# Moving VectorE's residual sum between the two reciprocals of the attention scaling

## The diff under test

A list names items 0, 2 and 3. The residual sum of the first norm becomes a function of its own; in these items `attend` calls it between its two reciprocals, and the first norm then begins with the statistics. Elsewhere, and where no attention is scaled, the order stays.

```diff
--- before.py
+++ after.py
@@ -57,6 +57,7 @@
 DOWN_AT = {0: (-2, 2), 2: (-2, 3), 3: (-2, 4), 4: (-1, 0), 6: (-1, 1)}
 VALUE_AT = {1: (0, 2), 4: (0, 3), 5: (0, 4), 6: (1, 0), 7: (1, 1)}
 UP_AT = {1: 0, 2: 1, 3: 2, 5: 3, 6: 4, 7: 5}
+SUM_FIRST = (0, 2, 3)
 RESIDUAL_AT = {1: (0, 1), 4: (2,), 6: (3, 4)}
 POOL_SHIFT = (1, 4, 5, 6, 7)
 
@@ -275,6 +276,14 @@
 
         def embedded(s, j):
             return j + 1 if s == 0 else NTL + s
+
+        def summed_first(s, j):
+
+            for i in SUM_FIRST:
+                lag, tile = PROJECT_AT[i]
+                if tile == j:
+                    return 0 <= G * (s - lag) + i - 3 < G * STEPS
+            return False
 
         def turn_bank(which, j):
             return 2 if which == "n" and j < 3 else 3
@@ -1847,12 +1856,17 @@
                 V.tensor_tensor(sc[:, k, :, :], sc[:, k, :, :], mx[:, k, :].unsqueeze(2).broadcast_to([TXT, NH, TXT]),
                                 ALU.subtract).then_inc(shifted_dve.sem, 1)
 
-            def first_norm(s, j):
-                m, l, k = tile_rows(j), s // GROUPS, (NTL * s + j) % 2
+            def first_sum(s, j):
+                m = tile_rows(j)
                 need(dve, pj_ps, s, j + 1)
                 need(dve, hb_ok, s, j + 1)
                 need(dve, u1_ok, s, j)
                 V.tensor_tensor(r1[0:m, :], bank[7][0:m, 0:D], hb[0:m, j, :], ALU.add).then_inc(r1_ok.sem, 1)
+
+            def first_norm(s, j):
+                m, l, k = tile_rows(j), s // GROUPS, (NTL * s + j) % 2
+                if not summed_first(s, j):
+                    first_sum(s, j)
                 need(dve, r1_ok, s, j + 1)
                 V.bn_stats(st1[0:m, :], r1[0:m, :]).then_inc(st1_ok.sem, 1)
                 need(dve, st1_ok, s, j + 1)
@@ -1900,6 +1914,12 @@
                 need(dve, pv_ps, 0, n + 1)
                 need(dve, aT_sb, 0, n)
                 V.reciprocal(rden[:, 0:TXT], pe_out[:, 2 * TXT:3 * TXT]).then_inc(rden_ok.sem, 1)
+                step = (n + 3) % G
+                if step in SUM_FIRST:
+                    lag, j = PROJECT_AT[step]
+                    project = (n + 3) // G + lag
+                    if is_group(project):
+                        first_sum(project, j)
                 V.reciprocal(rden[64:128, TXT:2 * TXT], pe_out[0:64, TXT:2 * TXT]).then_inc(rden_ok.sem, 1)
                 need(dve, rden_ok, 0, 2 * n + 2)
                 need(dve, pj_ps, s - 1, min(NTL, ((i + 1) * TXT - 1) // 128 + 1))
```

## The program it belongs to

```python
w = jnp.einsum('bhqd,bhkd->bhqk', q, k) * scale
w = w * causal + -10000.0 * (1.0 - causal)
w = w + ext_mask
p = jax.nn.softmax(w, axis=-1)
a = jnp.einsum('bhqk,bhkd->bhqd', p, v)
a = a.transpose(0, 2, 1, 3).reshape(B, S, D)
a = a @ c_proj_w[i] + c_proj_b[i]
n = layernorm(h + a, ln1_w[i], ln1_b[i])
m = gelu(n @ c_fc_w[i] + c_fc_b[i]) @ mlp_proj_w[i] + mlp_proj_b[i]
h = layernorm(n + m, ln2_w[i], ln2_b[i])
```

## Where the time went without the edit

| | |
|---|---|
| median of three runs | 1932.43 us (1928.85 to 1933.06) |
| profiled execution: time, span | 1930.59 us, 1928.8 us |
| granted TensorE clock, mean | 0.982 of full |
| TensorE (PE) busy | 1812.8 us, 94% |
| VectorE (DVE) busy | 1458.5 us, 76% |
| ScalarE (ACT) busy | 1333.9 us, 69% |
| GpSimd (POOL) busy | 1344.5 us, 70% |
| chain that ended last | PE 64%, DVE 17%, issue 10% |

### Its profile

How to read it: one execution, slowest core, us unless ns; L and a number is a source line. 1 busy time by engine, 2 the same in 40 slices (tenths; PEclk the granted TensorE clock), 3 DMA queues, 4 the chain that set the end, 5 groups by cost and what they waited for, 6 DMA issues and landing times.

```text
span 1928.8 us, 66079 instructions
## 1 busy us (share of the span) xinstructions
PE 1812.8 (94%) x24670; PEld 1352.1 (70%) x24670; DVE 1458.5 (76%) x3742; ACT 1333.9 (69%) x3003; POOL 1344.5 (70%) x1766
## 2 busy tenths in 40 slices
PE   5799999999999999999999999968899999999988
PEld 3677777777777777777777777735566666666666
DVE  4788888888888888888888887646666656665642
ACT  2487778777887777877777776136676767677752
POOL 6788888888888888888888887625555545554443
PEclk8799999999999999999999999989999999999989
DMA  7100000200002000020000010357656655565520
GB/s 238 44 28 17 19 18 20 73 17 19 17 20 74 17 20 19 17 74 18 19 20 17 17 31 27 122 159 198 172 149 154 163 148 151 153 164 148 140 61 17
DMA packets 114854, 144.57 MB, mean 75 GB/s; under 512 B 10033, under 2 KB 102475, under 8 KB 110145
## 3 DMA queue, kind: packets, MB, share of 16 engines
q1 hardware_dynamic: 113342, 137.89, 25.9%
q0 software_dynamic: 1200, 2.46, 0.4%
HBM read 66.88 MB, written 54.51 MB: 63 GB/s over the span
## 4 chain that ended last, share of the span: by engine, by line
PE 64%; DVE 17%; issue 10%; POOL 4%; ACT 3%; DMA 2%; SPq 2%; DVEq 0%; POOLq 0%; ACTq 0%
PE bank L1240 11%; PE bank L1317 6%; PE bank L1631 4%; PE bank L1149 4%; PE bank L1320 4%; DVE rden L1903 3%; DVE rden L1902 3%; PE bank L1159 3%; PE bank L1620 2%; DVE ej L2043 2%; PE bank L1571 2%; PE bank L1639 2%; PE bank L1523 2%; PE bank L1355 2%; PE bank L1623 2%
## 5 line engine op out<-in xcount | busy, mean ns | idle before, releaser
L681 POOL TENSOR_TENSOR sc_all<-sc_all,ext_all 77x924 f32<-77x924 f32 x160 | 316.5, 1978 | 28.8 <-DVE sc_all L1837 21.3
L936 ACT ACTIVATE pv_all<-bank 77x462 f32<-77x462 f32 x320 | 159.0, 548 | 165.5 <-PE bank L1159 164.8
L1240 PE MATMUL bank<-wc,gel 128*128 128x192 f32 (+1 forms) x1200 | 219.3, 333 | 25.8 <-DVE r L1855 22.2
L1837 DVE TENSOR_TENSOR sc_all<-bank,cst 77x924 f32<-77x924 f32 x160 | 178.3, 1114 | 70.8 <-PE bank L1149 68.8
L1015 ACT ACTIVATE ej<-ej,mn 128x159 f32<-128x159 f32 x480 | 198.3, 418 | 45.3 <-DVE mn L2043 45.1
L1240 PEld LDWEIGHTS bank<-wc,gel 128*128 128x128 f32 (+1 forms) x1200 | 192.5, 186 | 43.1 <-issue 38.8
L686 POOL TENSOR_TENSOR sc_all<-sc_all,mx 77x924 f32<-77x924 f32 x100 | 173.0, 1730 | 32.4 <-DVE mx L1842 32.3
L1842 DVE TENSOR_REDUCE mx<-sc_all 77x12 f32<-77x924 f32 x160 | 176.1, 1101 | 6.0 <-POOL sc_all L681 5.9
L1159 PEld LDWEIGHTS bank<-cst,sc_all 77*77 77x77 f32 x1920 | 158.4, 150 | 15.1 <-issue 9.9
L1159 PE MATMUL bank<-cst,sc_all 77*77 77x77 f32 x1920 | 161.3, 234 | 7.2 <-DVE sc_all L1837 7.1
L930 ACT ACTIVATE sc_all<-sc_all 77x924 f32<-77x924 f32 x160 | 156.0, 975 | 1.3
(11 more groups left out here) (191 smaller groups left out, 4904.9 us busy)
## 6 DMA issues: line engine op xcount, KB each, us to landing
pos_in<-pos_scratch SPq DMA_DIRECT2D x32, 954.0 KB, 5.6
pos_scratch<-pv_all SPq DMA_DIRECT2D x64, 285.0 KB, 4.6
pos_scratch<-pos_odd SPq DMA_DIRECT2D x64, 285.0 KB, 4.4
pv_all<-v_out SPq DMA_DIRECT2D x80, 115.5 KB
pos_scratch<-at_all SPq DMA_DIRECT2D x64, 142.5 KB, 3.4
pos_in<-pos_scratch SPq DMA_DIRECT2D x32, 238.5 KB, 6.0
row<-in_rows SPq DMA_DIRECT2D x5, 672.0 KB, 5.2
pat<-in_patches SPq DMA_DIRECT2D x21, 153.0 KB
```

What stands on the lines that cost most here:

```text
L681: nc.gpsimd.tensor_tensor(sc[:, k, :, :], sc[:, k, :, :], e.broadcast_to([TXT, NH, TXT]), ALU.add).then_inc(biased.sem, 1)
L1240: last = mm(bank[7][0:m, 0:D], gel[:, c, cols], wc2[:, l % 2, c * D:(c + 1) * D], start=(c == 0), stop=(c == MH - 1))
L1837: V.tensor_tensor(dst, src, msk, ALU.mult).then_inc(masked.sem, 1)
```

## Measured

New time over old: 0.9959, so close to no change.

The changed kernel takes 1922.05 us (median of 6 runs, 1919.77 to 1925.22), the kernel before 1930.3 us on the same chip (6 runs, 1928.85 to 1933.06): ratio 0.9959, 95% interval 0.9946 to 0.9971, 8.25 us less. The profiled execution of the changed kernel took 1925.22 us (span 1923.4 us), the slowest of its six, so the medians carry the size.

A forecast was written before the change was run, and what follows sets the result against it. In the three items with both norms, TensorE and VectorE were taken to bind together. VectorE's 6 us and TensorE's 2 to 3 us made 8.5 us off 1932.4 us, about 1924 us, range 1915 to 1932 us.

The forecast's parts named there:

- The wait goes almost everywhere: Items holding both norms: the sum starts 0.90 us earlier, exceeding TensorE's 0.32 us wait, so that wait should go almost everywhere.
- The most that can be had is 22.2 us: TensorE's whole wait for the residual sum before the down product, about 0.39 us a visit; removing it all gives 1910 us.
- VectorE wins 0.1 us an item, 6 us: VectorE's sum no longer has its dependent directly behind it: about 0.1 us an item gained, 6 us over 57 items.
- the slower side: VectorE could stall between the reciprocals awaiting the projection: net 0.1 us in each of 57 items, 1938 us; chance 0.08.
- TensorE's own gain survives by 2 to 3 us: Where VectorE has slack behind an item, TensorE's own gain from the removed wait survives too, estimated at 2 to 3 us more.

## Review

### Why the prediction was right, and where its sum was wrong

The forecast was 1924 us, 8.5 us less than 1932.4 us, with a range of 1915 to 1932 us and faster as the likely side. The kernel took 1922.05 us, 8.25 us less than the kernel before over six runs (1930.3 us; ratio 0.9959, 0.9946 to 0.9971). The time and the side came out right; two terms of the sum did not, and that they cancel is luck.

**The main cause: item 0.** A step is walked in eight items, one sequence each, and the sum was moved in items 0, 2 and 3. With the sum moved in item 0 alone the kernel took 1921.69 us against 1930.5 us, the whole gain; with it moved in items 2 and 3 alone 1930.21 us, nothing. In item 0 TensorE's down product no longer waits for bank 7: the item takes 7.35 us in place of 7.78 us, and 0.43 us in each of 20 steps is about 8.6 us. It is kept because VectorE follows: counted from one mask product (the scores times the causal mask, once an item) to the next, its own items 0 and 1 fell from 7.68 and 6.77 to 7.47 and 6.55 us, 0.43 us together, and it still has time to spare then (idle before the mask product of item 2: 1.08 us before, 0.86 us after).

**The wait goes almost everywhere: right.** TensorE's wait for the residual sum fell from 22.2 to 1.1 us.

**The most that can be had is 22.2 us: wrong as a measure.** It read the wait from the matmuls' idle time, 0.20 us in item 0. The weight load behind the same wait stood 0.41 us, and the item gained 0.43 us; items 2 and 3 gained 0.56 and 0.47 us. Over the run the idle time before these loads fell by 30.5 us (43.1 to 12.6 us). So more was freed than 22.2 us, and less kept.

**VectorE wins 0.1 us an item, 6 us: this failed.** VectorE's items 2 and 3 took 7.69 and 7.67 us before, 7.68 and 7.71 us after. The small gain that the prediction counted is there in item 3: the statistics come 1.78 us after the first reciprocal's start in place of 1.95 us, as the sum and the statistics each start about 0.08 us before the end of what stands ahead of them. But the norm's next product took 0.88 us in place of 0.61 us and lost it again. In item 2 the gain does not come about: the sum waits for its projection, which ends at 911.04 us, and starts 0.09 us after the first reciprocal's end. That is the stall which the prediction priced for the slower side; here the statistics come 0.08 us later than before (3.06 in place of 2.98 us after the mask product's start), and it costs the end nothing.

The second reciprocal gives nothing either way: it started 0.03 us after the sum's end (911.08 + 0.36, then 911.47 us), and before the change 0.04 us after the first reciprocal's (914.17 + 0.63, then 914.84 us). In the Trainium skill, "VectorE: DVE Perf Modes", section "Two Vector instructions with no wait between them", an instruction whose output starts in another group of 32 partitions than the last output into the same memory waits until all earlier ones have finished; the trace agrees, for this reciprocal writes partitions 64 to 128 behind an output that starts at 0, and it began just after the end of what stood ahead of it in both kernels.

**TensorE's own gain survives by 2 to 3 us: mis-sized.** It is the whole gain, about 8 us. The sum came out near the measured time because this term was too small by about what the VectorE term was too large.

**Where the rest went.** TensorE reaches item 4 about 1 us early and gives it back there: 8.58 us became 9.62 us. Its matmuls, which before waited 0.15 us for VectorE's last keys (read out of bank 7, which the down product writes next), now wait for the mask product (0.20 us), the attention product (0.43 us) and the last keys (0.16 us); the weight loads ahead of these stand idle for longer (0.66, 0.64 and 0.42 us, in place of 0.42 us at the last keys alone). VectorE's view marks no idle time from the mask product of item 2 to the last keys of item 4, 18.09 us before and 18.10 us after. Cutting VectorE's reciprocals of item 4 to one column, which leaves out part of its attention scaling, shows that this work holds TensorE. In the changed kernel item 4 fell to 9.15 us with one cut and 8.67 us with both, and the kernel to 1913.87 and 1905.92 us. In the kernel before it fell to 8.23 us with one cut or both, and the kernel to 1922.33 and 1920.07 us. So VectorE held item 4 by 0.35 us a step already before the change, and what TensorE won just ahead of it in items 2 and 3 could only turn into waiting. One cut alone had brought about 8 us to both kernels, more than expected for the kernel before; only the second told them apart.

### What to carry to other kernels

A removed wait is worth what the next bound behind it lets through: here 4 us of wait removed in item 0 were worth 8 us, and 17 us removed in items 2 and 3 were worth nothing, since VectorE had no idle time from there to item 4, where TensorE waits for it next. Compare the starts of one recurring instruction, item by item, before and after: the item that grew shows where the gain was given back. When a matmul waits, read the weight load ahead of it too, for in item 0 the matmul's idle time (0.20 us) showed half of what the wait cost (0.43 us).

### What the runs showed of the hardware that was not expected

In item 3 VectorE reached the statistics of the first norm 1.78 us after the first reciprocal's start, in place of 1.95 us (918.02 to 919.80 us; before 921.87 to 923.82 us). It lost that again in the norm's next product, which took 0.88 us in place of 0.61 us. In item 2 the same product takes 0.42 us in both kernels. Beside it in item 3 runs a GpSimd addition, which in item 2 has ended before; after the change, VectorE and GpSimd in item 3:

```profile
920.40 0.88 DVE L1877 SCALAR_TENSOR_TENSOR u<-r,mv,row 104x192 f32<-104x192 f32 x1
```

```profile
919.08 1.99 POOL L690 TENSOR_TENSOR sc_all<-sc_all,ext_all 77x924 f32<-77x924 f32 x1
```

And before:

```profile
924.43 0.61 DVE L1863 SCALAR_TENSOR_TENSOR u<-r,mv,row 104x192 f32<-104x192 f32 x1
```

```profile
922.84 1.98 POOL L681 TENSOR_TENSOR sc_all<-sc_all,ext_all 77x924 f32<-77x924 f32 x1
```

VectorE's product ends 0.21 us after GpSimd's in the one (921.28 and 921.07 us) and 0.22 us in the other (925.04 and 924.82 us): starting it earlier does not end it earlier. In the 17 later steps of the run it is 0.21 to 0.23 us in this item, in both kernels. That the addition holds the product up is read from these ends; no run took the addition away. In the Trainium skill, "SBUF — State Buffer", section "SBUF: two separate sides", the two engines share one pair of ports, and a VectorE instruction with two SBUF inputs is blocked while a GpSimd instruction that started first reads SBUF; these rows agree, as the addition started first in both and the product's end follows the addition's.
